# A decoder kernel's second attention: scores, values, then V on TensorE, exponentials ahead of the evictions on ScalarE

### What is the reference?

```python
def _attention(h, wq, bq, wk, bk, wv, bv, wo, bo):
    q = (h @ wq + bq).reshape(b, s, H, HD).transpose(0, 2, 1, 3)
    k = (h @ wk + bk).reshape(b, s, H, HD).transpose(0, 2, 1, 3)
    v = (h @ wv + bv).reshape(b, s, H, HD).transpose(0, 2, 1, 3)
    ...
    q = q * cos + _rotate_half(q) * sin
    k = k * cos + _rotate_half(k) * sin
    scores = jnp.einsum('bhqd,bhkd->bhqk', q, k) / math.sqrt(HD)
    scores = jnp.where(causal[None, None], scores, jnp.finfo(jnp.float32).min)
    probs = jax.nn.softmax(scores.astype(jnp.float32), axis=-1).astype(q.dtype)
    out = jnp.einsum('bhqk,bhkd->bhqd', probs, v)
    return out.transpose(0, 2, 1, 3).reshape(b, s, H * HD) @ wo + bo
```

### What was edited?

Two engines' programs are put in another order, within a step of the second attention. TensorE took the first V unit, scores, the second V unit, then the sum over keys (`values`); now it takes scores, `values`, then all V units, and goes on with the transposes and projections as before. ScalarE evicted the V units and the first group of transposes ahead of the exponentials of the scores; now it takes the exponentials first, then evicts the V units and the first group of transposes. The order on the other engines and all sizes and buffers stay as they are.

```diff
--- before.py
+++ after.py
@@ -878,14 +878,12 @@
                         for s in range(STEPS):
                             vs, wos = v_units(s), wo_units(s) if s < STEPS - 1 else []
                             ahead, turning = s + 1 < H2, 2 <= s < H2 + 2
-                            if vs:
-                                project_v(s, vs[0])
                             if 1 <= s <= H2:
                                 scores(s - 1)
-                            if len(vs) > 1:
-                                project_v(s, vs[1])
                             if s >= 3:
                                 values(s - 3)
+                            for t in vs:
+                                project_v(s, t)
                             if turning:
                                 turn(s - 2, 0)
                             if wos:
@@ -1281,16 +1279,10 @@
                             if 2 <= s < H2 + 2:
                                 normalised(s - 2)
                             vs = v_units(s)
-                            if vs:
-                                values_in(s, vs[0])
                             decays(s)
                             c_copy(s, True)
                             for k in states_in(s + 1):
                                 load_c(k)
-                            if len(vs) > 1:
-                                values_in(s, vs[1])
-                            if 2 <= s < H2 + 2:
-                                turn_out(s - 2, 0)
                             c_copy(s, False)
                             if 1 <= s <= H2:
                                 h = s - 1
@@ -1303,7 +1295,10 @@
                                         nc.scalar.activation(pf_at(h, t), scores_at(t), ACT.Exp,
                                                              bias=nmx[:, t:t + 1],
                                                              accum_out=sm[:, h % 2, t:t + 1]).then_inc(*sem)
+                            for t in vs:
+                                values_in(s, t)
                             if 2 <= s < H2 + 2:
+                                turn_out(s - 2, 0)
                                 turn_out(s - 2, 1)
                             if s >= 3:
                                 h = s - 3
```

### Where does the old version spend its time?

The page is one execution under the profiler, slowest core; times in us unless marked ns, Lnnn a source line. Parts: engine busy times, 40 slices in busy tenths (PEclk is TensorE's granted clock), DMA queues, the critical chain, the costliest instruction groups (busy, mean ns, idle before and its releaser), DMA issues. The chain is left out here.

```text
span 2853.9 us, 27894 instructions
## 1 busy us (share of the span) xinstructions
PE 2199.6 (77%) x9642; PEld 985.4 (35%) x9808; DVE 1909.1 (67%) x2564; ACT 1281.5 (45%) x2183; POOL 1274.7 (45%) x616
## 2 busy tenths in 40 slices
PE   2326566689978887689978887589978887699989
PEld 1101112344543223244543222244444222355544
DVE  5698865898874645798884654698894672545431
ACT  5234464355542554454542455355453354244432
POOL 2698882796642011596653011396572111111111
PEclk6656767899988999799988999799988898899989
DMA  4454553322214112232214102222215002122111
GB/s 191 120 151 163 159 192 104 112 69 86 89 51 81 42 38 60 75 107 80 83 58 98 42 11 72 86 92 81 83 63 113 30 13 74 48 74 74 60 56 59
DMA packets 72315, 238.44 MB, mean 84 GB/s; under 512 B 10400, under 2 KB 26272, under 8 KB 52464
## 3 DMA queue, kind: packets, MB, share of 16 engines
q1 hardware_dynamic: 46832, 152.76, 17.7%
q10 hardware_dynamic: 25344, 83.90, 8.9%
HBM read 190.35 MB, written 41.68 MB: 81 GB/s over the span
## 5 line engine op out<-in xcount | busy, mean ns | idle before, releaser
L1986 DVE TENSOR_REDUCE nm<-PS 128x1 f32<-128x512 f32 x512 | 333.5, 681 | 183.5 <-PE PS L964 180.7
L1488 POOL TENSOR_TENSOR ys<-ys,region 128x1024 f32<-128x1024 f32 x128 | 360.7, 2818 | 135.9 <-DVE region L1700 135.9
L1499 POOL TENSOR_TENSOR region<-region 128x1024 f32<-128x1024 f32 x128 | 358.8, 2804 | 54.6 <-DMA region<-xd_d 26.6
L1406 ACT ACTIVATE region<-PS 128x1024 f32<-128x1024 f32 x256 | 257.9, 1022 | 248.6 <-PE PS L975 221.9
L408 PE MATMUL PS<-ht,pair 128*128 128x512 bf16 x755 | 298.3, 395 | 66.4 <-PEq L424 58.5
L1696 DVE TENSOR_TENSOR_SCAN region<-region 128x1024 f32<-128x1024 f32 x96 | 330.1, 3438 | 13.7 <-ACT region L1164 10.9
L407 PE MATMUL PS<-ht,pair 128*128 128x512 bf16 x728 | 287.4, 395 | 63.1 <-ACT region L1212 23.4
L964 PE MATMUL PS<-region 96*128 96x512 bf16 x512 | 222.9, 441 | 144.6 <-DVE nm L1986 130.0
L1539 POOL TENSOR_TENSOR region<-region 128x512 f32<-128x512 f32 x128 | 202.7, 1593 | 248.7 <-DVE region L1722 244.9
L409 PE MATMUL PS<-ht,pair 128*128 128x512 bf16 x749 | 295.0, 394 | 0.7
L975 PE MATMUL PS<-region 99*128 99x512 bf16 x512 | 209.9, 431 | 55.5 <-ACT region L1406 48.1
(11 more groups left out here) (219 smaller groups left out, 4191.2 us busy)
## 6 DMA issues: line engine op xcount, KB each, us to landing
pair<-pair_d SPq DMA_DIRECT2D x96, 1024.0 KB, 5.1
region<-xd_d ACTq DMA_DIRECT2D x128, 256.0 KB, 3.5
pair<-chunks ACTq DMA_DIRECT2D x24, 1024.0 KB, 7.0
pair_d<-pair ACTq DMA_DIRECT2D x24, 1024.0 KB, 4.8
region<-stk_d SPq DMA_DIRECT2D x120, 128.0 KB, 5.0
stk_d<-region SPq DMA_DIRECT2D x20, 384.0 KB, 2.9
xt<-x SPq DMA_DIRECT2D x4, 1024.0 KB, 6.3
region<-region SPq DMA_DIRECT2D x32, 128.0 KB, 7.3
```

What stands on the lines that cost most here:

```text
L1406: nc.scalar.activation(pt1[:, n % 2, q - 1:q + 1], src, ACT.Exp, scale=SCALE1).then_inc(*Bf.one())
L1488: nc.gpsimd.tensor_tensor(y, y, mem.bx[:, i % 2], ALU.add).then_inc(s_["y_acc"], 1)
L1499: nc.gpsimd.tensor_tensor(mem.bx[:, i % 2], mem.du[:, NE * u:NE * (u + 1)], mem.bb[:, s % 2].unsqueeze(1).to_broadcast([P, NE, S]), ALU.mu ...
L1986: nc.vector.tensor_reduce(nm1[:, c % 2, i:i + 1], src, AX.X, ALU.max, negate=True).then_inc(*Af.one())
```

### What were the times without the change?

| | |
|---|---|
| measured time, median of 3 runs | 2856.39 us (2855.53 to 2860.47) |
| span of the profiled execution | 2853.9 us |
| mean granted TensorE clock | 0.867 of full |
| TensorE busy | 2199.6 us, 77% |
| VectorE busy | 1909.1 us, 67% |
| ScalarE busy | 1281.5 us, 45% |
| GpSimd busy | 1274.7 us, 45% |

### What did the forecast say?

The prediction took TensorE and VectorE as both close to full in the second attention, VectorE setting the pace with two scans in a step. Hand-overs 42 plus late output 36 minus 8 back gave +70 us, so 2926 us, range 2888 to 2965.

### Faster or slower?

Run time went up by 2.5%.

The changed kernel took 2926.79 us (median of 4 runs, 2923.06 to 2933.49) against 2855.96 us before: 1.0249 times, 95% interval 1.0226 to 1.0272, so 71 us slower. The profiled execution, the slowest of the four, has a span of 2931.7 us, 77.8 us more than before; its granted clock is 0.863 (0.867 before).

A forecast was written before the change was run, and what follows sets the result against it.

The forecast's parts named there:

- hand-overs: Second attention, PSUM bank shared by V units and transposes: 14 open places per item at about 0.75 us, 42 us in all.
- late output: Items with scans: the output's low part starts later as evictions wait for exponentials; 23 us per item, 12 net, 36 in all.
- give-back: Second attention, scores standing first: where VectorE waited for scores, at most 1 us a step comes back, some 8 in all.
- strongest way to the other side: Items with scans: evictions hide in TensorE's slack, earlier maxima give 1 us in most steps; 2845 us. Faster had chance 0.06.

### Why was the prediction right in its total and wrong in its parts?

**The main cause.** The change made the kernel 71 us slower mainly because ScalarE's eviction of the attention output (its bf16 high part) came to stand behind V and transpose evictions that themselves waited. VectorE, which was busy for 224.65 of 250 us in an item with scans, waited for it before it could write the low part: 34.0 us instead of 4.5 in the second item. With the high part moved right behind the exponentials and nothing else altered, the changed kernel took 2869.6 us instead of 2926.8. That is 57 of the 71 us.

**The direction and the total.** A slower kernel at 2926 us was forecast, 2926.8 was measured. The closeness is luck in part: the sum was 42 us for hand-overs of the one PSUM bank, 36 for the late output and 8 back, and each of these terms was off. Taken from the kernels that had one cost or both mended, the sum reads about 32 us for hand-overs and 72 for the late output, less 15 that the two share, less 19 back, in all 70. The kernel with both mended differs from the change in one more place of ScalarE's order, so these four are sizes and not exact prices.

**The hand-overs (42 us forecast) were right per piece and too dear as a sum.** A V unit right ahead of another user of the PSUM bank was to cost 0.75 us, times 14 places, times four items. In the fourth item, where TensorE alone sets the pace (busy for 220.62 of 225 us before), the trace shows just that: 14 waits, 10.8 us. The distance from its first head to its sixteenth grew by 12.8 us, of which 2.2 come of an earlier first head. In the three items with scans TensorE and VectorE are both about 90% busy, and the same 14 places cost less. With the sum over keys put behind the first V unit, which took 6.1 of the 10.8 us of waits out of the fourth item, the changed kernel gained 17 us in all: 7.7 in the fourth item and only 3 to 5 in each of the others, where VectorE's wait for the high part covered the rest. With the high part early already, that edit, together with ScalarE's first V eviction ahead of the high part, gained 32 us in all: 9 in the fourth item and 6 in each of the others. So the step that failed is the multiplication by four at the full price of 10.5 us. TensorE's waits are not free in the items with scans either, and as some of the 14 waits were left in these kernels (eight and five in the fourth item), their full price there is open.

**The late output (36 us forecast, 57 measured) had the right mechanism, and too much was struck off.** It was forecast that the V eviction would wait for the exponentials, the transposes for the V eviction, the high part for the transposes, and VectorE for the high part, 23 us per item in the three items with scans. Of these, 11 per item were then taken off as counted with the hand-overs already. Moving the high part forward gave back 57 us, 20 to 22 per item from the first head to the sixteenth. With the gaps on TensorE filled as well, an early high part was worth 72 us (2909.6 to 2837.4), 23 per item, just as forecast before the deduction. Of the loss only 15 us in all are shared with the hand-overs, where 33 had been struck off. The hand-overs priced too high and the deduction made too large offset each other, and that is a good part of why the total came out.

The size within a step was off too. With two V units the low part of the output was forecast 5.3 us later than the 7.0 us after the maxima that it took before; in step 6 of the second item (counted from 0) it came 14.6 us after them, 7.6 later, and VectorE waited 8.4 us. Such waits in the other steps of that item were smaller: 5.8 us in the other two steps with two V units, 2.3 to 4.3 in steps 3 to 5, 0.8 or 0.9 in four more. In step 6 TensorE had stood idle for 3.56 us until the bank was free, and the matmuls of the second V unit then ran at 0.63 us each instead of 0.38: the unit took 5.3 us (1309.44 to 1314.74) where 2.6 had been put in. The granted clock, the last column but two, was half in that stretch and full soon after:

```profile
1309.40:1314.70 5.30, 5.26 (x12) 1.65 (x12) 2.62 (x3) 0.00 (x0) 2.52 (x2) 0.50 0.00 0
1316.00:1318.40 2.40, 2.40 (x14) 1.10 (x12) 0.00 (x0) 0.60 (x1) 0.87 (x1) 1.00 0.77 304
```

The Trainium skill has this in "TensorE: Matmul & The Clock Gate", in the section "What's actually happening": the array runs at 1.2 GHz when it is idle or cold and at 2.4 GHz when it is busy. The trace agrees, with the 0.50 and 1.00 above. Over the second item's 16 heads the granted clock was 0.94 against 0.99 before.

**The give-back (8 us forecast) was probably too small.** It was said that scores gain little by standing first, since they waited for GpSimd's rotation already. In the second item that holds for six heads near its beginning and one near its end. In four other steps VectorE waited for scores, 8.8 us in all, and these waits vanished. When both costs were taken away together (sum over keys behind the first V unit; high part ahead of the second V eviction and the transposes) the kernel took 2837.4 us, 0.9931 times the one before (0.9913 to 0.9949). That arrangement is not the change itself, as the output's eviction is also earlier in it than before, so how much of its 20 us belongs to scores and exponentials in front is open.

**The two halves.** They were not separated in the forecast, and they do not add up. TensorE's order alone took 2921.6 us, ScalarE's alone 2981.3, both together 2926.8. With TensorE's alone, VectorE waited 20.9 us in the second item for decays of the scan that ScalarE computed behind a V eviction; with the decays put first that kernel took 2888.1 us. With ScalarE's alone, TensorE waited up to 8.8 us for a V eviction behind the exponentials. So each half brings the V unit and its eviction out of step with the other engine. The order of a queue decides here: the Trainium skill ("PSUM — Partial Sum Buffer", section "Engine vs sequencer instructions") says that ScalarE's and VectorE's queues are strict FIFO. The traces agree: the high part waited behind evictions it does not depend on, and moving it forward took VectorE's wait from 34.0 to 0.4 us.

**The strongest way to the other side** was forecast at 2845 us: evictions hidden in TensorE's slack and earlier maxima. It did not come about with this change, since the output stood behind the evictions. With both costs taken away the kernel did come out faster, at 2837 us; that it was by this mechanism is not shown, and TensorE still waited 14.2 us for V evictions in the second item.

### What carries over to other kernels?

When instructions are reordered on an in-order engine, list every instruction that the moved ones now stand in front of and ask which other engine waits for it; here the one that cost 57 us was not moved at all, it only stood behind those that were. Price a new wait stage by stage: in full where its engine sets the pace, by less where another engine is as busy. Two costs that fall on different engines hide only part of each other. A single buffer between two engines needs other work between its uses, and an order that suits one engine has to be checked against the order of the engine that empties the buffer.

### What did the runs show of the hardware?

- A gap on TensorE can cost more than its length. Changed kernel, second item: after 3.21 us of idle time the next four transposes took 1.09 us together, where four took 0.60 before it, and the granted clock was 0.52 from 1333 to 1336 against 1.00 from 1327 to 1329.5:

```profile
1326.58 0.60 PE L756 MATMUL PS<-identf,region 128*128 128x128 f32 x4
...
1332.98 1.09 PE L756 MATMUL PS<-identf,region 128*128 128x128 f32 x4 [3.21 <-ACT region L1194]
```

Not every such gap did: in the kernel before, TensorE stood for 3.23 us until 1221.11, and the granted clock from 1217 to 1230 was 1.00.

- A scan on VectorE took 2.28 us when GpSimd stood still and 4.21 us when it met a GpSimd instruction. Changed kernel, second item, lines of DVE and POOL:

```profile
1321.09 2.28 DVE L1691 TENSOR_TENSOR_SCAN region<-region 128x1024 f32<-128x1024 f32 x1
...
1330.55 2.34 POOL L1483 TENSOR_TENSOR ys<-ys,region 128x1024 f32<-128x1024 f32 x1
1330.83 4.21 DVE L1691 TENSOR_TENSOR_SCAN region<-region 128x1024 f32<-128x1024 f32 x1
```

The GpSimd instruction ended at 1332.89; 2.28 us later is 1335.17, and the scan ended at 1335.04. So the scan seems to have done its work after the other and not beside it, which agrees with the Trainium skill ("SBUF — State Buffer", section "Who interferes with whom"): a VectorE instruction with two SBUF inputs contends with a GpSimd instruction that reads SBUF. It would also mean that engines which wait more make each other's work look cheaper: the mean of the commonest form of scan (96 of 128) was 3199 ns in the changed kernel against 3438 before, though the kernel was slower.
